# State-space boundary between batches: the three-way split of the log decays placed behind the values of the fourth token block

### What does this kernel compute?

```python
zxbcdt = x @ W_in                      # z, xs (the values), B, C, dt_raw of every token
dt = softplus(dt_raw + dt_bias)
a = exp(-exp(A_log) * dt)              # the decay of one step
phi = cumsum(dt, axis=1)[..., None] * rope_freqs
xh = xs.reshape(Bsz, T, N_HEADS, HEAD_DIM)
u = xh * dt[..., None]
h = a_t[..., None, None] * h + u_t[..., None] * b_t[:, :, None, :]     # per step
y = einsum('bhpn,bhn->bhp', h, c_t)
```

### Which lines change?

`steps_split()` is no longer called behind `normal_bc()` and ahead of the loop over the blocks. It is called inside the loop, at `c == 3`, behind `values(3)`, `scaled(3)` and, where a batch is done, `results(1)`. The instructions are the same ones.

```diff
@@ VectorE, between(done, more)
                         squares_bc()
                         steps_sums()
                         normal_bc()
-                        steps_split()
                     if done:
                         dve.wait_ge(s["g_root"], groot.next())
...
                         if done and c % 2:
                             results(c // 2)
+                        if more and c == 3:
+                            steps_split()
                     if done and not more:
                         gTr.n += NT
```

### What did one profiled run look like?

One profiled execution on the slowest core, in us unless ns is written; L12 is line 12 of the kernel. 1 busy time (PEld: TensorE's weight loads), 2 busy tenths in 40 slices (PEclk: granted clock), 3 DMA queues, 4 the chain that ended last, 5 costly groups with the idle time before them and its releaser, 6 DMA issues. The chain is left out here.

```text
span 6318.8 us, 143584 instructions
## 1 busy us (share of the span) xinstructions
PE 5043.5 (80%) x47932; PEld 3253.4 (51%) x47932; DVE 4382.2 (69%) x8850; ACT 2715.4 (43%) x4034; POOL 1175.1 (19%) x2987
## 2 busy tenths in 40 slices
PE   4888788788878779769967995897699576786799
PEld 2555555455555545445644664565456434444455
DVE  4887788698788835478758765876687465666455
ACT  2554454455445412135633662464356443453421
POOL 2101110100111100104411440243044211221100
PEclk8888788888878889879978996998799788988999
DMA  3443444244244320010101101010101111111300
GB/s 80 96 95 78 108 97 109 79 95 99 72 117 97 85 57 14 27 41 26 28 24 39 29 22 51 20 27 19 47 25 27 43 61 55 47 49 64 99 14 14
DMA packets 216452, 359.42 MB, mean 57 GB/s; under 512 B 59492, under 2 KB 129140, under 8 KB 214660
## 3 DMA queue, kind: packets, MB, share of 16 engines
q1 hardware_dynamic: 215940, 352.58, 21.0%
HBM read 131.84 MB, written 66.65 MB: 31 GB/s over the span
## 5 line engine op out<-in xcount | busy, mean ns | idle before, releaser
L963 ACT ACTIVATE n_PT<-n_PS 128x1024 f32<-128x1024 f32 (+1 forms) x768 | 776.7, 1015 | 319.8 <-PE n_PS L865 146.6
L1021 DVE TENSOR_REDUCE n_mp<-n_PS 128x1 f32<-128x512 f32 (+3 forms) x1536 | 738.7, 550 | 111.6 <-PE n_PS L817 76.8
L728 POOL TENSOR_SCALAR_AFFINE_SELECT n_PT<-n_PT 128x256 f32<-128x256 f32 (+2 forms) x2048 | 652.5, 346 | 857.3 <-ACT n_PT L963 811.6
L1524 PE MATMUL s_PS<-s_RX,s_RB 64*128 64x192 f32 x4096 | 566.9, 434 | 137.8 <-DVE s_E L1918 71.2
L1524 PEld LDWEIGHTS s_PS<-s_RX,s_RB 64*128 64x128 f32 x4096 | 467.6, 253 | 269.4 <-issue 172.0
L1021 DVE TENSOR_REDUCE a_mp<-a_PS 128x1 f32<-128x512 f32 (+3 forms) x768 | 381.2, 551 | 187.1 <-PE a_PS L817 167.5
L1762 ACT ACTIVATE s_E<-s_PS 128x512 f32<-128x512 f32 x512 | 277.8, 595 | 441.1 <-PE s_PS L1513 440.5
L252 PE MATMUL m_ps<-m_xT,m_W 128*128 128x512 f32 x1024 | 464.5, 596 | 2.5 <-DVE m_Wd L431 2.5
L817 PE MATMUL n_PS<-n_KT,n_QT 112*128 112x512 bf16 (+3 forms) x1536 | 424.7, 339 | 45.2 <-DVE n_mp L1021 17.5
L1918 DVE TENSOR_TENSOR s_E<-s_E,s_PS 128x512 f32<-128x512 f32 x512 | 333.2, 681 | 176.9 <-ACT s_Btok L1773 174.7
L883 PE MATMUL n_PS<-n_PT,n_Vst 128*9 128x128 f32 x12288 | 418.5, 277 | 37.1 <-POOL n_PT L728 27.0
(11 more groups left out here) (482 smaller groups left out, 10263.8 us busy)
## 6 DMA issues: line engine op xcount, KB each, us to landing
s_CS<-s_AK SPq DMA_DIRECT2D x1024, 128.0 KB, 2.4
s_tauB<-s_tau_rows SPq DMA_DIRECT2D x272, 128.0 KB, 2.5
n_QT<-n_mst SPq DMA_DIRECT2D x128, 128.0 KB
n_q_parts<-n_QpT SPq DMA_DIRECT2D x48, 256.0 KB
n_QT<-n_q_parts SPq DMA_DIRECT2D x128, 96.0 KB
s_DR<-s_decays SPq DMA_DIRECT2D x512, 3.0 KB
s_DW<-s_decays SPq DMA_DIRECT2D x512, 3.0 KB
s_xs_rows<-s_Y SPq DMA_DIRECT2D x4, 2048.0 KB, 8.1
```

Of the source, the lines that this page charges most:

```text
L728: return self.pool.affine_select(out=x, in_=x, compare_op=ALU.is_ge, fill=0.0, base=base, pattern=[[0, n] for n in shape[:-1]] + [[sign, s ...
L963: act.activation(self.PT[g % 2][:, u, 0:n], self.ubuf(at)[:, 0:n], ACT.Exp).then_inc(self.s["P_taken"], 1)
L1021: ins = dve.tensor_reduce(self.mp[:, k0 // 4, 0, i:i + 1], bank[:, col:col + kn * P], AX, ALU.max)
L1524: mm = pe.matmul(GB[1 - k % 2][:, hh, c, :], RB[q][r, t:t + P], RX[q][r, 2 * k + c, :], start=True, stop=True)
```

### What were the times without the change?

| what | value |
|---|---|
| time, median of 3 | 6319.26 us (6318.66 to 6326.13) |
| the profiled execution | 6320.65 us, its span 6318.8 us |
| mean granted clock of TensorE | 0.872 |
| busy share of the span, TensorE / VectorE / ScalarE / GpSimd | 80% / 69% / 43% / 19% |
| projections `inputs_zx` (L1617) | 128 matmuls, 592 ns the median |
| taking the values (L2037) | 32 copies, 22.1 us busy, 90.5 us idle before them |

### What was predicted before the run?

VectorE was taken to set the pace ahead of block 0's values, TensorE behind them. Gains of 6.1 + 3 x 3.1 = 15 to 7.6 + 3 x 5.8 = 25 us, taken as 21, gave 6298 us, range 6290 to 6310 us.

### Did it help?

About level: a run takes 0.38% less time than it did.

| | before | changed |
|---|---|---|
| time, median of 6 | 6323.74 us (6318.66 to 6329.23) | 6299.52 us (6285.01 to 6304.39) |
| ratio | | 0.9962, 95% interval 0.9949 to 0.9974 |
| profiled execution, its span | 6320.65 us, 6318.8 us | 6304.39 us, 6302.5 us |
| mean granted clock of TensorE | 0.872 | 0.867 |

The kernel became faster by 24 us (16 to 32 us by the interval). The head of the page after, with the busy time and share of each engine, shows that no work went: VectorE is busy 4381.3 us, and it was 4382.2 us.

A forecast was written before the change was run, and what follows sets the result against it.

The forecast's parts named there:

- VectorE as the pace ahead of block 0's values and TensorE as the pace behind them: In each boundary, VectorE's 6.12 us split precedes block 0's values; moved, they are taken 6.1 us earlier, with no work removed.
- 3.1 us for each of three stops: In the three boundaries with a batch done, TensorE's wait ahead of block 2 goes, giving 3.1 us each.
- 2.7 us more if the clock then stayed up: In those three boundaries, block 2's eight matmuls fall from 6.29 to 3.60 us, making 5.8 us each.
- 6.1 us for the first boundary: In the first boundary TensorE waits 7.36 us, more than the split is long, so about 6.1 us come back.
- up to 1.5 us more by the clock: In the first boundary, the matmuls behind the stop fall from 5.10 to 3.60 us, up to 1.5 us.
- the values of block 4: The moved split delays these by some 3 us, but TensorE wants their bank only for block 6, later than that.
- SyncE store the parts some 20 us later: SyncE's store and decay-row loads move some 20 us later, still ending before the sines; copies begin about 1725, not 1730.78.
- The rival, by which the late store would hold the copies of the sines back: SyncE's in-order queue starts the copies some 3 us later in four boundaries, ending about 6331 us; no chance of its own.
- The sum of 15 to 25 us: Gain over four boundaries: 6.1 + 3 x 3.1 = 15 us at least, 7.6 + 3 x 5.8 = 25 us at most.

### Why was the prediction right?

The main cause is shown: VectorE's split stood between TensorE and the bank for block 2, and TensorE stopped for 3.11 us in each boundary with a batch done and 7.36 us in the first. With the split moved from ahead of block 0's values to behind block 3's the stop is gone from the three, and 1.27 us of it are left in the first. In the last such boundary the start of block 2's matmuls moves 3.28 us nearer to block 1's, and they take 3.60 us and not 6.29: 5.97 us, which is all that the boundary lost (63.59 to 57.62 us). With the split behind block 1 in place of block 3 the boundary took the same 57.63 us and the kernel 6302.07 us, against 6302.02 us for the changed kernel on the same chip.

Point by point:

- It took VectorE as the pace ahead of block 0's values and TensorE as the pace behind them. Right: with the split out of the way block 0's values are taken 6.13 us earlier after the scan of the log decays (6.96 and not 13.09 us). VectorE's busy time is the same (4382.2 and 4381.3 us), and the boundaries are shorter by 22.7 us in sum.
- It put 3.1 us for each of three stops, and 2.7 us more if the clock then stayed up. Both came: the three boundaries lost 5.95, 6.01 and 5.97 us, slightly over the 5.8 us that it had as the most, since the start of block 2's matmuls moved by 3.28 and not 3.11 us. That the low clock was the price of the stop is shown by the kernel before with the stop filled by matmuls whose result is thrown away: with the wait as long as ever, block 2's matmuls took 3.60 us at a granted clock of 1.00, which is 2.4 GHz, and the boundary 61.06 us. The Trainium skill, "TensorE: Matmul & The Clock Gate", section "Part 1: The HAM clock gate", says that the throttled state is the default and that activity releases it. By that rule the fill should hold the clock, and the trace agrees, with 1.00 over it.
- It put 6.1 us for the first boundary and up to 1.5 us more by the clock. The step that failed is this last term. The stop did fall by 6.09 us (7.36 to 1.27), but the matmuls behind it rose from 5.10 to 6.37 us. Their granted clock was 0.57, so they ran mostly at 1.2 GHz, and the net was 4.80 us. The sum looked at one stop alone. Ahead of it stands another of 2.20 us, in which TensorE waits for VectorE's scans, and then 1.18 us of small transposes; the change leaves both in place. That these two kept the clock low is the likely reason and not shown, as no run filled them. The term is also not steady: with the split in its old place these eight matmuls took 5.10, 6.75 and 6.54 us in three profiles (the second with GpSimd's copies put behind the split), so the first boundary took 51.70, 52.89 and 53.23 us; with the change it took 46.90 and 47.09 us in two profiles, and the matmuls 6.37 and 6.53 us. The 3.60 us that the forecast hoped for came in none of them.
- It had the split delay the values of block 4 by some 3 us, to no effect. Right in kind: it was 2.17 us, and TensorE came for that bank 8.5 us after they were taken (1681.87 to 1690.34).
- It had SyncE store the parts some 20 us later and still be done with the decay rows before the sines. It was 17.7 us later, with 10.4 us to spare. The rival, by which the late store would hold the copies of the sines back and the time end at about 6331 us, did not occur: the copies start 50.67 us after the scan and not 56.64.
- The sum of 15 to 25 us, taken as 21 us, stands against 22.7 us in the boundaries of the traces and 24 us (16 to 32 us) between the medians.

The rival that VectorE's split and GpSimd's copies hindered each other was tried by itself: with GpSimd's copies put behind the split and the split left in its old place, the last preparing boundary took 63.33 us against 63.59, and the kernel 0.9992 of the time before (0.9982 to 1.0002). The hindrance is real (a copy took 0.41 us and not 1.41) and worth 0.3 us there, and 1.0 us over the four boundaries.

What stays open is why layers whose instructions are the same took 7.8 us more in the profile of the changed kernel than in the one before. Of that, 7.0 us lie in the last stretch (1295.3 against 1288.3 us), which took 1290.1 us in a second profile of the changed kernel. So most of it is no effect of the change, and the spread of the runs covers it.

### What carries over to other kernels?

Where one engine is the pace of a first stretch and another of the next, look for work in the first that nothing in it needs, and put it behind the step that releases the other engine. Then check who consumes its result: here SyncE's queue had more than 10 us before the copies that the next batch waits for. Count a stop of TensorE together with the matmuls behind it: here a stop of 3.1 us cost 6.0 us. But do not count on the clock to come back where another stop and little work stand just ahead, as in the first boundary, where a stop of 7.36 us fell to 1.27 us and the matmuls behind it still took 6.37 us.

### What did the runs show of the hardware?

- A shorter stop need not give a better clock. In the first boundary the matmuls ran slower behind a stop of 1.27 us (6.37 us) than behind one of 7.36 us (5.10 us); in the last preparing one they took 6.29 us behind 3.11 us and 6.55 us behind 2.60 us. When the clock comes back varies from run to run, by up to 1.65 us in these eight matmuls (5.10 to 6.75 us in the first boundary), and within one profile too (5.13 and 6.55 us, both behind a stop of 2.6 us).
- GpSimd's copies of 128x256 float32 took 0.86 to 0.88 us where they began beside the split's casts, 1.41 us beside its subtractions, which read two tensors in SBUF, and 0.41 us beside VectorE's copies out of PSUM. Over all 64 of them GpSimd was busy 40.3 us before and 26.8 us after the change, off the path. The Trainium skill, "GPSIMD Engine Reference", section "1. Specifications", says of GpSimd's SBUF interfaces that they are shared with VectorE and contended by instructions with two SBUF inputs. The trace agrees, with 1.33 against 1.22 us for the subtraction itself.
